# Attention on one Trainium2 chip: DMA transposes replaced by products in 32 weight columns and 32 x 32 turns on VectorE

**Profile.** One profiled execution on the slowest core, in us unless ns is written; L12 is line 12 of the kernel. 1 busy time (PEld: TensorE's weight loads), 2 busy tenths in 40 slices (PEclk: granted clock), 3 DMA queues, 4 the chain that ended last, 5 costly groups with the idle time before them and its releaser, 6 DMA issues.

```text
span 1501.9 us, 21375 instructions; the slowest of 8 cores (1493.3 to 1502.0 us)
## 1 busy us (share of the span) xinstructions
PE 1417.1 (94%) x8720; PEld 668.3 (44%) x8720; DVE 763.9 (51%) x1476; ACT 486.0 (32%) x825; POOL 149.1 (10%) x185
## 2 busy tenths in 40 slices
PE   5999999999999999999999999999999979987784
PEld 2444444444444444444444444444444447752221
DVE  2344334534543543543445344345445537789987
ACT  3331022122122122122122212222212137888997
POOL 0000000000000000000000000000001022201554
PEclk9999999999999999999999999999999989986777
DMA  8984004646362753476345474446324276612447
GB/s 272 319 252 124 0 17 73 96 71 91 72 122 46 113 91 65 88 109 90 71 91 94 62 120 89 64 85 116 60 56 97 53 223 226 197 51 78 163 164 257
DMA packets 224450, 170.11 MB, mean 113 GB/s; under 512 B 175296, under 2 KB 191824, under 8 KB 223328
## 3 DMA queue, kind: packets, MB, share of 16 engines
q1 hardware_dynamic: 217008, 135.90, 38.2%
q0 software_dynamic: 6912, 32.30, 11.4%
q10 hardware_dynamic: 432, 0.54, 0.1%
HBM read 118.62 MB, written 41.94 MB: 107 GB/s over the span
## 4 chain that ended last, share of the span: by engine, by line
PE 83%; ACT 7%; DMA 5%; DVE 3%; issue 2%; SPq 1%; DVEq 0%; ACTq 0%
PE ps L393 29%; PE ps L407 28%; PE ps L382 7%; PE ps L369 7%; PE ps L441 3%; ACT arenaA L691 3%; PE ps L322 2%; PE ps L460 2%; DMA arenaA<-arenaA 2%; PE ps L528 1%; PE ps L420 1%; DMA vw<-wqt 1%; DMA vw<-wkt 1%; ACT arenaA L704 1%; DMA vw<-wo 1%
## 5 line engine op out<-in xcount | busy, mean ns | idle before, releaser
L407 PE MATMUL ps<-vw,arenaA 128*128 128x512 bf16 x2048 | 452.7, 379 | 4.1 <-DMA arenaA<-arenaA 2.4
L393 PE MATMUL ps<-xT,arenaA 128*128 128x512 bf16 x2048 | 452.5, 379 | 0.8 <-ACT arenaA L633 0.8
L407 PEld LDWEIGHTS ps<-vw,arenaA 128*128 128x128 bf16 x2048 | 200.2, 98 | 246.3 <-DMA arenaA<-arenaA 3.4
L819 DVE TENSOR_REDUCE small<-ps 128x1 f32<-128x512 f32 x256 | 175.0, 684 | 253.4 <-PE ps L393 249.7
L633 ACT ACTIVATE arenaA<-ps,small 128x1024 bf16<-128x1024 f32 x128 | 141.5, 1110 | 497.2 <-DVE small L832 497.2
L393 PEld LDWEIGHTS ps<-xT,arenaA 128*128 128x128 bf16 x2048 | 198.2, 98 | 233.0 <-ACT arenaA L633 1.1
L853 DVE SCALAR_TENSOR_TENSOR arenaA<-ps,small,arenaA 128x1024 f32<-128x1024 f32 x32 | 41.1, 1284 | 151.1 <-PE ps L407 151.1
L382 PE MATMUL ps<-xT,arenaA 128*128 128x512 bf16 x512 | 111.8, 379 | 0.0
L691 ACT ACTIVATE arenaA<-ps 128x1024 bf16<-128x1024 f32 x107 | 107.7, 1054 | 10.8 <-PE ps L528 10.3
L369 PE MATMUL ps<-arenaA,xT 128*128 128x512 bf16 x512 | 110.8, 379 | 0.0
L626 ACT ACTIVATE arenaA<-ps,ubias 128x512 bf16<-128x512 f32 x64 | 44.0, 688 | 163.1 <-PE ps L382 163.1
(11 more groups left out here) (101 smaller groups left out, 1004.0 us busy)
## 6 DMA issues: line engine op xcount, KB each, us to landing
vw<-xt SPq DMA_DIRECT2D x32, 512.0 KB, 10.1
arenaA<-x SPq DMA_DIRECT2D x32, 512.0 KB, 8.3
y<-arenaA SPq DMA_DIRECT2D x33, 256.0 KB, 3.1
f1b<-f POOLq DMA_DIRECT2D x32, 256.0 KB, 6.9
hsp<-arenaA POOLq DMA_DIRECT2D x32, 256.0 KB, 4.6
f2b<-f POOLq DMA_DIRECT2D x32, 256.0 KB, 7.3
arenaA<-f1b SPq DMA_DIRECT2D x32, 256.0 KB, 3.6
vw<-f2b SPq DMA_DIRECT2D x8, 1024.0 KB, 6.2
```

Source lines behind the costliest of these rows:

```text
L393: mm = e.matmul(bank(kb), A[:, QP + c * 512 + (i % 4) * 128:QP + c * 512 + (i % 4 + 1) * 128], B[:, c * S + h * 2048 + kb * 512:c * S + h ...
L407: mm = e.matmul(bank(bk), A[:, PT + (n % 2) * 2048 + kt * 128:PT + (n % 2) * 2048 + (kt + 1) * 128], V[:, (h * 16 + kt) * 1024 + v * 512:( ...
L819: e.reduce_max(sm(n // 2, kb), bank(kb), AX.X)._wait_ge(t_sc, 4 * n + kb + 1).then_inc(v_mx, 1)
```

**Old kernel.**

| what | value |
|---|---|
| time, median of 3 runs | 1505.99 us (1502.02 to 1669.03) |
| the profiled execution's own time | 1503.55 us |
| its span, slowest core | 1502.0 us (cores 1493.3 to 1502.0) |
| busy share PE / PEld / DVE / ACT / POOL | 94% / 44% / 51% / 32% / 10% |
| instructions | 21375, of them 8720 matmuls |
| granted TensorE clock, mean by core | 0.962 to 0.970 |
| chain that ended last | PE 83%, ACT 7%, DMA 5%, DVE 3%, issue 2% |

**Task.**

```python
# x: 8 x 4096 x 1024, one batch element on each core
qkv = x @ W_qkv + b_qkv; q, k, v = split(qkv, 3)           # D = 1024, one head
attn = softmax(q @ k.T / 32)                               # 4096 x 4096
x = layernorm(x + (attn @ v) @ W_out + b_out)
# mixture of 16 x 4 experts over groups of 16 tokens
logits = x_grouped @ controller + tie                      # tie: linspace(0, 1e-6)
perm = (logits == max over the 16 tokens of a group)
sel = perm.T @ x_grouped; inner = relu(sel @ f1 + bias); inter = inner @ f2
x = layernorm(x + perm @ inter)
```

**Patch.** The scores of 128 queries are computed as four groups g of 32 queries. For each group, four matmuls with 32 weight columns write the four partition quadrants a of one bank, each with a quarter of the keys, so that a bank holds 32 queries x 2048 keys instead of 128 queries x 512 keys. In this layout 32 x 32 turns on VectorE (`turn`) bring the exponents into the form that the context products take as weights, and no DMA transpose is needed. The context products are also issued as four matmuls of 32 weight columns, one for each group of queries. Since the 32 queries' keys lie in four quadrants, maxima and sums are now combined across quadrants with small copies (`half_bias`, `weights_of`), and the exponents are taken in four pieces of 512. The normalised tile is turned in 32 x 32 blocks on VectorE and moved between quadrants by 16 plain DMA copies (`move_h`); for the last two tiles TensorE turns it and ScalarE copies it. The declarations of semaphores are left out here.

```diff
--- before.py
+++ after.py
...
@@ -169,17 +169,39 @@
     def x_at(i):
         return l_x[i % 3], 16 * (i // 3 + 1)
 
-    def pt_at(n, p):
-        return l_pt[(n % 2) * 2 + p], 16 * (n // 2 + 1)
-
-    def pt_of(n, p):
-        return A[:, PT + (n % 2) * 2048 + p * 1024:PT + (n % 2) * 2048 + (p + 1) * 1024]
+
+
+    def keys_of(c, h, a):
+        return B[:, c * S + h * 2048:c * S + (h + 1) * 2048].rearrange("p (k a j) -> p a k j", a=4, j=32)[:, a]
+
+    def turned(n):
+        return A[:, PT + (n % 2) * 2048:PT + (n % 2 + 1) * 2048]
+
+
+    quad = lambda a: slice(32 * a, 32 * a + 32)
+
+    def part_max(n):
+        return BN[:, 32 + (n % 2) * 16:48 + (n % 2) * 16]
+
+    def group_max(i):
+        return BN[0:32, 64 + (i % 2) * 8:72 + (i % 2) * 8]
+
+    def score_bias(n):
+        return BN[:, 80 + (n % 2) * 4:84 + (n % 2) * 4]
+
+    def part_sum(i):
+        return BN[:, 88 + (i % 2) * 8:96 + (i % 2) * 8]
+
+    SUM4, GSUM = BN[0:32, 104:136], BN[0:32, 136:144]
 
     def hs_at(i):
         return l_hs[i % 2], 16 * (i // 2 + 1)
 
     def ht_at(i):
-        return l_ht[i % 2], 16 * (i // 2 + 1)
+        return (l_ht[i % 2], 256 * (i // 2 + 1)) if i < NT - 2 else (c_ht, i - NT + 3)
+
+    def ht_of(i):
+        return HTV(i).rearrange("p (a c q) -> p a c q", a=4, c=8)
 
     def value_bank(s):
         return (s + 2) % 8 if s < 60 else 4 + s % 4
@@ -387,14 +409,25 @@
 
         def scores(n):
             i, h = n // 2, n % 2
-            for kb in range(4):
+            for g in range(4):
                 for c in range(NC):
-                    w = ready(*(taken(kb) if c == 0 else []), *([(c_q, n + c + 1)] if n % 8 == kb == 0 else []))
-                    mm = e.matmul(bank(kb), A[:, QP + c * 512 + (i % 4) * 128:QP + c * 512 + (i % 4 + 1) * 128],
-                                  B[:, c * S + h * 2048 + kb * 512:c * S + h * 2048 + (kb + 1) * 512], start=c == 0, stop=c == NC - 1)
-                    mm._maybe_wait_ge(w)
+                    w = ready(*(taken(g) if c == 0 else []), *([(c_q, n + c + 1)] if n % 8 == g == 0 else []))
+                    q0 = QP + c * 512 + (i % 4) * 128 + g * 32
+                    for a in range(4):
+                        mm = e.matmul(bank(g)[quad(a), :].rearrange("p (k j) -> p k j", j=32), A[:, q0:q0 + 32], keys_of(c, h, a),
+                                      start=c == 0, stop=c == NC - 1, tile_position=(0, 32 * a))
+                        mm._maybe_wait_ge(w if a == 0 else None)
                 mm.then_inc(t_sc, 1)
-                free[kb] = (c_ex, 2 * n + kb // 2 + 1)
+                free[g] = (c_ex, 4 * n + g + 1)
+
+        def turn_h(i):
+            bk = chosen_bank(i)[0]
+            w = ready(*taken(bk), (v_h, i + 1))
+            for c in range(NC):
+                mm = e.transpose(bank(bk).bitcast(BF16)[:, c * 128:(c + 1) * 128], HV(i)[:, c * 128:(c + 1) * 128], IDT[:])
+                mm._maybe_wait_ge(w if c == 0 else None)
+            mm.then_inc(t_ht, 1)
+            free[bk] = ht_at(i)
 
         def context(n):
             i, h = n // 2, n % 2
@@ -403,10 +436,15 @@
             for kt in range(16):
                 for v in range(2):
                     bk = 4 + 2 * h + v
-                    w = ready(*([pt_at(n, kt // 8)] if kt % 8 == v == 0 else []), *(taken(bk) if kt == 0 else []))
-                    mm = e.matmul(bank(bk), A[:, PT + (n % 2) * 2048 + kt * 128:PT + (n % 2) * 2048 + (kt + 1) * 128],
-                                  V[:, (h * 16 + kt) * 1024 + v * 512:(h * 16 + kt) * 1024 + (v + 1) * 512], start=kt == 0, stop=kt == 15)
-                    mm._maybe_wait_ge(w)
+                    w = ready(*([(v_pt, 2 * n + 2)] if kt == v == 0 else []), *(taken(bk) if kt == 0 else []))
+                    for g in range(4):
+                        q0 = kt * 128 + g * 32
+                        mm = e.matmul(bank(bk)[quad(g), :], turned(n)[:, q0:q0 + 32],
+                                      V[:, (h * 16 + kt) * 1024 + v * 512:(h * 16 + kt) * 1024 + (v + 1) * 512],
+                                      start=kt == 0, stop=kt == 15, tile_position=(0, 32 * g))
+                        mm._maybe_wait_ge(w if g == 0 else None)
+                if n == NH - 2 and kt == 8:
+                    turn_h(NT - 2)
             mm.then_inc(t_ct, 1)
             for v in range(2):
                 free[4 + 2 * h + v] = (v_m2 if h else v_m1, i + 1)
@@ -417,7 +455,7 @@
                 e.wait_ge(l_cb, 16)
             w = ready(*taken(bk), ht_at(i))
             for c in range(NC):
-                mm = e.matmul(bank(bk)[:, 0:128], CB[:, c * 128:(c + 1) * 128], HTV(i)[:, c * 128:(c + 1) * 128],
+                mm = e.matmul(bank(bk)[:, 0:128].rearrange("p (a q) -> p a q", a=4), CB[:, c * 128:(c + 1) * 128], ht_of(i)[:, :, c],
                               start=c == 0, stop=c == NC - 1)
                 mm._maybe_wait_ge(w if c == 0 else None)
             mm.then_inc(t_lg, 1)
@@ -483,11 +521,11 @@
                 product1(0, (0,))
                 for b in range(6):
                     gather(1, b)
+                turn_h(NT - 1)
+                product1(1, (0,))
             for i in logits_in(n):
                 if n < NH - 2 or n >= NH:
                     logits(i)
-            if n == NH:
-                product1(1, (0,))
             if n == NH + 1:
                 for b in range(6):
                     gather(2, b)
@@ -628,14 +666,19 @@
 
         def exponent(n):
             i, h = n // 2, n % 2
-            for p in range(2):
-                w = ready(*([pt_at(n - 1, p)] if n >= 1 else []), (v_hb, 3 * n + 3))
-                a = e.activation(A[:, P + p * 1024:P + (p + 1) * 1024], PS[:, p * 1024:(p + 1) * 1024], AF.Exp, bias=sm(i, 8), scale=SCALE,
-                                 accum_out=sm(i, 10 + 2 * h + p))
+            for g in range(4):
+                w = ready(*([(v_pt, 2 * (n - 1) + g // 2 + 1)] if n >= 1 else []), (v_hb, 8 * n + 8))
+                a = e.activation(A[:, P + g * 512:P + (g + 1) * 512], bank(g), AF.Exp, bias=score_bias(n)[:, g:g + 1], scale=SCALE,
+                                 accum_out=part_sum(i)[:, h * 4 + g:h * 4 + g + 1])
                 a._maybe_wait_ge(w).then_inc(c_ex, 1)
 
+        def keep_turned(i):
+            src = bank(chosen_bank(i)[0]).bitcast(BF16).rearrange("p (c a q) -> p c a q", c=8, a=4)
+            w = ready((t_lg, i - 1), (t_ht, i - NT + 3))
+            e.activation(ht_of(i).rearrange("p a c q -> p c a q"), src, AF.Identity)._maybe_wait_ge(w).then_inc(c_ht, 1)
+
         def weights_of(i):
-            e.activation(sm(i, 16, 2), sm(i, 6, 2), AF.Exp, bias=sm(i, 15), scale=SCALE)._wait_ge(v_wt, 7 * i + 2).then_inc(c_wx, 1)
+            e.activation(sm(i, 16, 2), sm(i, 6, 2), AF.Exp, bias=sm(i, 15), scale=SCALE)._wait_ge(v_wt, 20 * i + 7).then_inc(c_wx, 1)
 
         def rstd(i):
             o = (i % 2) * 16
@@ -667,10 +710,13 @@
                 exponent(n + 1)
                 if n % 2 == 0:
                     weights_of(n // 2)
+            if n == NH - 2:
+                keep_turned(NT - 2)
             if n == NH:
                 for u in (0, 1):
                     for b in range(6):
                         take(u, b)
+                keep_turned(NT - 1)
             if n == NH + 1:
                 for b in range(6):
                     take(2, b)
@@ -815,37 +861,67 @@
         for t in range(NT - 2):
             values(t)
 
-        def maximum(n, kb):
-            e.reduce_max(sm(n // 2, kb), bank(kb), AX.X)._wait_ge(t_sc, 4 * n + kb + 1).then_inc(v_mx, 1)
+        def maximum(n, g):
+            e.reduce_max(part_max(n)[:, g:g + 1], bank(g), AX.X)._wait_ge(t_sc, 4 * n + g + 1).then_inc(v_mx, 1)
 
         def row_const(i):
-            w = ready((v_c, i) if i else (v_wc, 1), x_at(i))
+            w = ready((v_c, i) if i else (v_wc, 1), *([ht_at(i - 2)] if i >= 2 else []), x_at(i))
             a = e.scalar_tensor_tensor(SCR if i else A[:, PT + 2048:PT + 3072], XV(i), 1.0, WC[:], ALU.mult, ALU.mult, accum_out=sm(i, 5))
             a._maybe_wait_ge(w).then_inc(v_c, 1)
 
         def half_bias(n):
             i, h = n // 2, n % 2
-            w = ready(*([(c_ex, 2 * n)] if n else []), (v_mx, 4 * n + 4))
-            e.reduce_max(sm(i, 4), sm(i, 0, 4), AX.X)._maybe_wait_ge(w).then_inc(v_hb, 1)
-            w = ready((v_c, i + 1), (v_hb, 3 * n + 1))
-            e.tensor_tensor(sm(i, 6 + h), sm(i, 4), sm(i, 5), ALU.add)._maybe_wait_ge(w).then_inc(v_hb, 1)
-            e.tensor_scalar(sm(i, 8), sm(i, 6 + h), sm(i, 5), -SCALE, ALU.subtract, ALU.mult)._wait_ge(v_hb, 3 * n + 2).then_inc(v_hb, 1)
+            for a in range(1, 4):
+                w = ready((v_mx, 4 * n + 4))
+                c = e.tensor_copy(part_max(n)[0:32, 4 * a:4 * a + 4], part_max(n)[quad(a), 0:4])
+                c._maybe_wait_ge(w).then_inc(v_hb, 1)
+            parts = part_max(n)[0:32].rearrange("p (a g) -> p g a", a=4)
+            m = group_max(i)[:, 4 * h:4 * h + 4]
```

(91 more changed lines are left out.)

**Forecast.** TensorE was taken to set the attention's pace. From 1506 us, less 5 for the DMA transposes, plus 4 for TensorE's loss and 10 for late score banks behind VectorE, came 1515 us, range 1494 to 1600.

**Effect.** New time over old: 1.0505, so slower.

The kernel after is slower: the ratio of its time to that of the kernel before is 1.0505, 95% interval 1.0397 to 1.0613. The profiled execution took 1573.91 us, with spans of 1564.7 to 1572.4 us on the eight cores, against 1503.55 us and 1493.3 to 1502.0 before. Executions in the chip's slower state (1616.15 and 1774.62 us after, 1529.9 and 1669.03 us before) are left out of the ratio; the others took 1573.91, 1579.01 and 1586.89 us after, 1502.02 and 1505.99 us before.

The account below looks back on a forecast made before the run.

Parts of the forecast that it names:

- slower products on TensorE: Attention products: four streams with weight loads take 62 ns a matmul, 1016 us instead of 905, total about 1620 us; no separate chance.
- a VectorE whose work bounds every tile: Attention: VectorE bounds every tile by 1.5 us more, giving a total of some 1560 us; no separate chance given.
- The step that TensorE keeps its pace with four products side by side: Attention scores and context: four 32-column matmuls run together within the 221 ns of one, needing 55 ns each.
- The rival of 62 ns from one product to the next: Attention products: 16384 matmuls at 62 ns each take 1016 us instead of 905, total about 1620 us; no separate chance.
- The step that TensorE loses 0 to 9 us: Attention products split into 32 columns: pace kept, with a small loss of 0 to 1%, 0 to 9 us.
- The step that VectorE has 23 to 24 us of work in a tile: Attention: turns and 23 more small operations raise VectorE's work from about 13.8 to 23 to 24 us per 28.1 us tile.
- The step that VectorE costs 5 to 15 us because it is nearly full: Attention: VectorE nearly fills the tile, so score banks come free 1 or 2 us late in some tiles; 5 to 15 us in all.
- The step that removing the DMA transposes gives back 3 us, and 2 or 3 at the tail: Attention: the transposes lie off the path; removal returns some 3 us of waits and 2 or 3 us at the last tiles.

**Why the prediction was right in its range and wrong in its size.**

The prediction said 1515 us, within 2% as the likeliest outcome, with up to 1600 us in its range. The kernel after took 1573.91 to 1586.89 us, a ratio of 1.05: inside that range, but on the side that was given a chance of 0.40, and some 75 us over the kernel before where 9 were forecast. That the time lies in the range is luck. The range reached so far up because of two rivals, slower products on TensorE (1620 us) and a VectorE whose work bounds every tile (1560 us), and neither came about.

**Main cause.** The kernel is slower because the row constant on VectorE, which writes a throwaway result into the scratch that the 16 quadrant copies of the previous normalised tile read, waits for the last of these copies, and it stands in VectorE's order ahead of the biases for the exponents. It waited 90.6 us in 23 tiles, some 3.9 us each; the exponents and then the scores came late by what the slack didn't cover. With that throwaway result written elsewhere, and all else the same, the kernel took 1522.89 us, and the profiled span fell from 1572.4 to 1520.8 us: 52 of the 70 us that it lay above the 1502.0 us of the kernel before. (By the ratios, 1.0505 and then 1.0118, it is some 58 of 76 us.) With the row constant merely moved behind the turns the kernel took 1522.04 us, and with half of the copies left out 1522.5 us. Of the 52 us, 37 are idle time of TensorE in the attention (46.3 us against 8.8), and 8.5 are the scores of five half tiles, which ran at a lower granted clock behind waits of 2.1 to 3.1 us; the rest wasn't traced.

**The step that TensorE keeps its pace with four products side by side was right.** A run of 128 products of 32 columns follows the one before after 6.91 to 6.92 us, where 32 products of 128 columns took 6.91. The rival of 62 ns from one product to the next didn't come about; it is 54 ns. The Trainium skill, "TensorEngine Tiling (Array Packing)", Key Properties, says that different tiles of the array can load weights and multiply in parallel. By that rule the pace can be kept, and the trace agrees. The same page of the Trainium skill, section Restrictions, has column tiling turn off the fast weight load. In this trace a weight load took 97 to 98 ns, as it did before, and the loads stayed hidden behind the products.

**The step that TensorE loses 0 to 9 us was too small and missed its cause.** Nothing is lost inside a stream, but each change between 32 and 128 columns costs 0.10 us. The kernel before, with its context products alternating between the two widths, took 1615.08 us, 103 us more for 1024 changes. The kernel after has four changes per tile, 128 in all, some 13 us. The same page of the Trainium skill, Key Properties, states that changing the tiling mode drains TensorE. By that rule a change costs time, and the trace agrees, with 0.10 us each. The trace of the kernel before could have shown it. Just ahead of the four products of 32 columns at 1398.86 us, from which the prediction took 0.41 us for a group, stands this row:

```profile
1398.55 0.38 PE L539 MATMUL ps<-wcrow,identb 128*128 128x512 bf16 x1
```

The four start 0.31 us behind this product of 128 columns, where in an unbroken stream one follows the other after 0.22 (6.91 us for 32).

**The step that VectorE has 23 to 24 us of work in a tile was right, but it was held against the shortest tile.** 760 us in 32 tiles are 23.8 us. The terms in it were off by a little: a turn of 1024 bf16 elements took 1245 ns and not 1110. But a tile has 28.1 us only without query blocks. With them, as the work was counted, it has 1013 / 32 = 31.7 us on average, and 23.8 us of work fill three quarters of that.

**The step that VectorE costs 5 to 15 us because it is nearly full was the one that failed.** The place was right: score banks came free late, 31.5 us in 18 waits of up to 3.1 us. The reason and the size were not. With the wait for the copies removed and VectorE's work unchanged, TensorE waited only 1.4 us for exponents, and with another 52 us taken off VectorE the time was 1521.53 us beside 1522.89. What cost was a wait on another queue, 52 us where 5 to 15 were forecast. The prediction summed VectorE's instructions and never timed the 16 copies, nor asked who waits for them. The diff had both: sixteen DMA issues in place of one, and a new `ht_at(i - 2)` among the waits of the row constant. One copy follows the other after 0.86 us in the queue, so 16 of them are 13 us, and the row constant is ready to start some 11 us behind the first of them (709.76 against 698.95 us in the tile that was traced).

**The step that removing the DMA transposes gives back 3 us, and 2 or 3 at the tail, was half right.** The waits for them, 2.4 us, are gone, and with them 1.7 us of a lower granted clock behind the longest: in the kernel before, a context behind a wait of 1.97 us took 8.77 us where the others take 7.07. But the tail got longer. From the end of the last scores to the end of the last context product it took 22.2 us in the kernel with the row constant moved behind the turns, where it was 16.6 before. There the logits waited 1.1 us for ScalarE's copy of the turned tile, the context 2.3 us for VectorE, and while the last context products ran, the granted clock was 0.67 where it was 1.00 in the kernel before: 2.4 of those 6 us. This is what the windows view shows for these last products, before and then with the row constant behind the turns (length, then busy PE, PEld, DVE, ACT, POOL; granted clock, DMA share, GB/s):

```profile
1210.00:1217.00 7.00, 6.34 (x30) 2.86 (x30) 0.68 (x4) 0.00 (x0) 0.00 (x0) 1.00 0.81 228
```

```profile
1226.00:1234.00 8.00, 7.60 (x100) 3.18 (x104) 0.35 (x2) 0.00 (x0) 0.00 (x0) 0.67 0.53 176
```

So the 70 us are 52 for the wait for the copies and 18 for the rest. The 52 were shown by taking the wait away in three ways. Of the 18, some 13 are the changes of width: their price was shown by multiplying them, and the sum in the kernel after is that price times their number. The others were read from the timelines alone, and no run takes them away: between 5 and 6 us at the end of the attention, less the 4 that the DMA transposes had cost, and some 3 us a little earlier. There, with the row constant behind the turns, TensorE waited 1.4 us at 1160.75 and 2.5 us at 1170.57, where the kernel before has one wait of 0.8 us. Ahead of them three small copies on VectorE spread over 5.8 us in place of 0.5; why, stays open.

**What to carry to other kernels.**

When a change replaces one DMA by many, time the whole row of issues in its queue, and then look for every instruction that waits for the last of them, above all one whose result nobody needs: where such an instruction stands in its engine's order decided here whether the wait cost nothing or 52 us. A busy share of 70% on an engine says little about that; which instruction of it stands ahead of the critical one says more. Products in 32 columns side by side cost nothing more here as long as they followed each other, so count the changes of width.

**What the runs showed of the hardware.**

- A change between products of 32 and of 128 weight columns cost TensorE 0.10 to 0.11 us in either direction; 1024 of them cost 103 us.
- Four products of 128 x 32 weights side by side over 512 columns, with new weights for each, kept up with one of 128 columns for 16384 products: 6.91 us for 128 of them.
- Copies of 32 partitions from arenaA to arenaA, issued in a row, followed each other every 0.86 us in their queue (12.86 us for 15), and one landed 1.9 us after its issue in the median. So the last of 16 landed some 15 us behind the issue of the first.
- TensorE's granted clock fell behind some short waits: the scores of five half tiles behind waits of 2.1 to 3.1 us took 8.8 us in place of 7.1, once with a clock of 0.50 from 551 to 553 us. Behind other waits of up to 2.5 us the products kept their pace.
- A 32 x 32 turn of 1024 bf16 elements on VectorE took 1245 ns, where one of 4096 f32 elements took 4446 ns.
